# Loading the edge features of a group apart from the five other words of its rows

## What was changed

In layer 0 the features get a semaphore of their own for each buffer, on which only the transposes wait; the rows' semaphore now counts the rest alone (16 instead of 32 a group), and POOL and VectorE wait on that. The rest of group g is loaded under the conditions of before except that of the transposes. Behind it in SyncE's program comes the load of the features of group g+1: it waits for the transposes of group g-1, whose buffer it takes, and for the gathers of the first half of group g-1, where before it waited for the gathers of all of that group and for its selections. The first three groups' features are loaded behind their rests.

```diff
-        s_e = [signals("rows0 rows1" + (" zero" if n else "") + (" tr tc m1 hid w prod" if n != 2 else ""), n) for n in range(4)]
+        s_e = [signals("rows0 rows1" + (" zero" if n else " ef0 ef1") + (" tr tc m1 hid w prod" if n != 2 else ""), n) for n in range(4)]
...
+                def group_of(g):
+
+                    return src[:, bass.ds(g, 1), :].rearrange("p g (t c) -> p (g t) c", t=GT)
+
+                def features(g, q):
+
+                    wait(sp, S["tr"], g - 1)
+                    wait(sp, S["arrived_tiles"], g * 2 - 3)
+                    sp.dma_start(rows_a(q)[0].rearrange("p (t c) -> p t c", t=GT), group_of(g)[:, :, 0:A_SH]).then_inc(S[f"ef{q}"].sem, 16)
+
                 def body(g, half, q):
 
                     if not L.compact:
                         wait(sp, S["arrived_tiles"], g * 2 - 2)
                     wait(sp, S["sel"], g * 2 - 2)
-                    if L.mlp:
+                    if L.mlp and not L.rowsA:
                         wait(sp, S["tr"], g - 1)
                     if L.rowsA:
-                        one = src[:, bass.ds(g, 1), :].rearrange("p g (t c) -> p (g t) c", t=GT)
-                        ef, rest = rows_a(q)
-                        sp.dma_start(ef.rearrange("p (t c) -> p t c", t=GT), one[:, :, 0:A_SH]).then_inc(S[f"rows{q}"].sem, 16)
-                        sp.dma_start(rest, one[:, :, A_SH:A_W]).then_inc(S[f"rows{q}"].sem, 16)
+                        sp.dma_start(rows_a(q)[1], group_of(g)[:, :, A_SH:A_W]).then_inc(S[f"rows{q}"].sem, 16)
...
                 for g in range(2):
                     body(g, 0, g)
+                    if L.rowsA:
+                        features(g, g)
...
                 for g in range(2, GROUPS):
                     body(g, g // 2, g % 2)
+                    if L.rowsA and g == 2:
+                        features(g, g % 2)
+                    if L.rowsA and g + 1 < GROUPS:
+                        features(g + 1, 1 - g % 2)
...
-                        wait(pool, S[f"rows{q}"], (g // 2 + 1) * 32)
+                        wait(pool, S[f"rows{q}"], (g // 2 + 1) * 16)
...
-                    wait(dve, S[f"rows{q}"], (half + 1) * (32 if n == 0 else 16))
+                    wait(dve, S[f"rows{q}"], (half + 1) * 16)
...
-                    wait(pe, S[f"rows{q}"], (half + 1) * (32 if n == 0 else 16))
+                    wait(pe, S[f"ef{q}" if n == 0 else f"rows{q}"], (half + 1) * 16)
```

## What the kernel has to compute

```python
h = jnp.maximum(_layernorm(x, axis=-1), 0.0)
# layer 0, for every edge
rhat = edge_attr / jnp.linalg.norm(edge_attr, axis=-1, keepdims=True)   # edge_attr_3
sh1 = SQRT3 * rhat
w = jax.nn.relu(edge_feature @ W_fc1) @ W_fc2                           # edge_attr_64
w0, w1, w2, w3, w4 = jnp.split(w, [64, 128, 160, 192], axis=-1)
xs = s[dst]
xv = v[dst]
out0a = w0 * xs
out0b = w3 * (jnp.einsum('emi,ei->em', xv, sh1) * INV_SQRT3)
out1a = (w1 * xs)[:, :, None] * sh1[:, None, :]
out1b = w2[:, :, None] * xv
out1c = w4[:, :, None] * (jnp.cross(xv, sh1[:, None, :]) * INV_SQRT2)
tp = jnp.concatenate([out0a, out0b, ...], axis=-1)
agg = jax.ops.segment_sum(tp, src, num_segments=N) / DENOM
```

## Where the time went without the edit

| what | value |
|---|---|
| time, median of 3 runs | 5686.32 us |
| profiled execution: its time, its span | 5679.22 us, 5677.6 us |
| layer 0's gathers, first and last start | 1127.4 and 2301.1 us |
| the gathers' number and duration (min, median, max) | 880; 940, 947, 1203 ns |
| 1600 to 1900 us: PE, VectorE, ScalarE, POOL busy | 288.24, 220.22, 181.03, 216.22 us |
| the same stretch: granted PE clock, DMA share | 1.00, 0.43 |
| chain that ended last, over the whole span | issue 27%, POOL 26%, PE 12%, DMA 8% |

### Its profile

The page is one execution under the profiler, slowest core; times in us unless marked ns, Lnnn a source line. Parts: engine busy times, 40 slices in busy tenths (PEclk is TensorE's granted clock), DMA queues, the critical chain, the costliest instruction groups (busy, mean ns, idle before and its releaser), DMA issues.

```text
span 5677.6 us, 105248 instructions
## 1 busy us (share of the span) xinstructions
PE 4346.9 (77%) x24426; PEld 3353.5 (59%) x24426; DVE 3528.0 (62%) x11475; ACT 3413.1 (60%) x14606; POOL 4008.2 (71%) x4336
## 2 busy tenths in 40 slices
PE   7795122099999999979999998555556788888998
PEld 5553011066666666867788887444444576667777
DVE  8896000177777777657778887333333477777888
ACT  0000000065655655468889997677778777788896
POOL 5777777777777777467777775777777657777775
PEclk8897555599999999989999998555555699999999
DMA  9625453144444444123333332333333223333332
GB/s 315 181 76 120 112 122 88 50 89 90 89 88 91 89 88 88 37 72 79 79 80 81 80 81 54 79 78 80 79 81 80 64 62 79 78 80 80 80 80 55
DMA packets 632976, 504.26 MB, mean 89 GB/s; under 512 B 424231, under 2 KB 538342, under 8 KB 630455
## 3 DMA queue, kind: packets, MB, share of 16 engines
q0 software_dynamic: 183824, 307.52, 21.6%
q1 hardware_dynamic: 430566, 156.52, 12.1%
q10 hardware_dynamic: 17984, 33.56, 1.6%
HBM read 400.41 MB, written 96.88 MB: 88 GB/s over the span
## 4 chain that ended last, share of the span: by engine, by line
issue 27%; POOL 26%; PE 12%; DMA 8%; DVE 5%; DVEq 1%; SPq 0%; POOLq 0%; ACT 0%; ACTq 0%
POOL gath L948 18%; POOL gath L926 8%; DMA gath<-table,rows 5%; DMA gath<-table,acc 3%; PE bank L1931 3%; PE bank L1985 2%; PE bank L1935 2%; DVE acc L1516 2%; PE bank L1937 1%; PE bank L1909 1%; PE bank L1977 1%; DVE work L1529 1%; DVE work L1532 1%; DVE work L1550 0%; DVEq L1516 0%
## 5 line engine op out<-in xcount | busy, mean ns | idle before, releaser
L948 POOL DMA_INDIRECT gath<-table,acc x2346 | 2224.4, 948 | 818.7 <-issue 682.0
L1108 ACT ACTIVATE sel<-acc,rows 128x32 f32<-128x32 f32 x10560 | 2293.1, 307 | 469.6 <-DVE acc L1507 469.2
L1516 DVE TENSOR_TENSOR acc<-acc,bank 128x160 f32 (+1 forms) x3520 | 1211.6, 344 | 920.9 <-PE bank L1931 575.5
L1935 PE MATMUL bank<-work,sel 128*128 128x160 f32 (+1 forms) x5280 | 1400.9, 347 | 143.7 <-DVE acc L1516 133.1
L1937 PE MATMUL bank<-work,sel 128*128 128x160 f32 x5280 | 1156.6, 301 | 0.0
L1935 PEld LDWEIGHTS bank<-work,sel 128*128 128x128 f32 x5280 | 839.7, 190 | 435.2 <-issue 411.3
L926 POOL DMA_INDIRECT gath<-table,rows x880 | 844.2, 959 | 336.8 <-issue 233.9
L1909 PE MATMUL bank<-w,work 64*128 64x224 f32 (+2 forms) x5280 | 924.5, 370 | 71.7 <-DVE work L1532 54.7
L781 POOL DMA_INDIRECT rows_a<-acc x782 | 755.7, 966 | 282.7 <-issue 237.3
L1937 PEld LDWEIGHTS bank<-work,sel 128*128 128x128 f32 x5280 | 915.1, 191 | 45.8
L1931 PE MATMUL bank<-gath,sel 128*128 x1760 | 571.4, 500 | 419.0 <-POOLq L934 365.4
(11 more groups left out here) (288 smaller groups left out, 3641.1 us busy)
## 6 DMA issues: line engine op xcount, KB each, us to landing
rows<-rows_b SPq DMA_DIRECT2D x330, 128.0 KB
gath<-table,acc POOLq DMA_INDIRECT x2346
rows_a<-acc ACTq DMA_DIRECT2D x1, 30360.0 KB, 103.0
rows<-rows_a SPq DMA_DIRECT2D x110, 256.0 KB
acc<-in_rows_a SPq DMA_DIRECT2D x34, 793.5 KB, 7.4
rows_b<-gath SPq DMA_DIRECT2D x16, 896.0 KB, 10.5
gath<-table,rows POOLq DMA_INDIRECT x880
acc<-in_rows_b SPq DMA_DIRECT2D x34, 368.0 KB, 3.8
```

The source lines that it names most:

```text
L948: pool.indirect_dma_start(gath_all[:, u, :], None, table_dram[n][:, :], bass.IndirectOffsetOnAxis(ap=index[:, k:k + 1], axis=0)).then_inc( ...
L1108: i = act.activation(sel[q][:, t, at:at + BIN], hot, ACT.Copy, scale=e[:, k:k + 1])
L1516: dve.tensor_tensor(sums, sums, bank(6 + b, P, 256 * h, 256 * h + L.width), ALU.add).then_inc(S["fl"].sem, 1)
L1935: pe.matmul(out, sel[qv][:, t, 96:224], work[:, a + NF:a + NF + L.width], start=True, stop=False, skip_group_check=True)
```

## Measured

The edit hardly moved the run time (-0.34%).

| | before | after |
|---|---|---|
| time, median of 7 runs each | 5675.21 us (5672.41 to 5687.12) | 5659.12 us (5650.48 to 5663.51) |
| profiled execution: time, span | 5679.22, 5677.6 us | 5651.99, 5650.1 us |
| layer 0's gathers, first to last start | 1127.4 to 2301.1: 1173.7 us | 1126.3 to 2276.3: 1150.0 us |

The ratio of the two is 0.9966, 95% interval 0.9957 to 0.9975: faster by 0.34%, about 19 us; the two medians lie 16 us apart. Of the 27.5 us between the two profiled spans, 23.7 lie in layer 0's stage.

The account below looks back on a forecast made before the run. The prediction took layer 0's edge stage to be bound by POOL's gathers, with PE almost full too. From 5686.32 us it took 20 us for product waits and 5 for landing waits, 25 in all: 5661 us, range 5638 to 5688.

Parts of the forecast that it names:

- the transposes' wait: Layer 0, PE: transposes wait 0.30 us a group for the row load; sending features ahead removes at most 33 us.
- who ended POOL's waits: Layer 0, POOL: waits for products that free gather buffers, 6.8 us above the floor per 400; about 20 us gained.
- the landing waits: Layer 0, POOL: waits for a gather to land, 26 us, should shrink by perhaps a fifth, 5 us.
- strongest case for slower: Layer 0: features meet undisturbed gathers, landing waits double from 26 to 52 us, about 5710 us; slower given chance 0.07.

## Review

### Why the time fell, and where the prediction missed

**Outcome and sum.** 0.34% or 19 us faster was measured (16 us between the medians of seven runs), 25 us forecast. The way and the rough size came, the mechanism that carried most of it did not, so the size owes much to luck. That 5659.12 us lies within 2 us of the forecast 5661 is luck too: the forecast was counted from 5686.32 us, and seven runs put the kernel before at 5675.21.

**Main cause.** In layer 0 the gathers on POOL set the pace, 880 of them in groups of eight at 1.25 us each, with three under way. A row load sent while a gather is being made delays that gather's landing or the next one's, and POOL stands still at the third gather behind the late one. Features and rest together left during the second gather of a group, which then took 3.33 us from start to landing, against 2.87 us in a run without feature loads; the fifth and sixth gathers stood 42.5 us above their pace over the stage. With the features half a group away the second gather lands after 2.79 us, and the fifth and sixth stand 6.3 us; the sixth now lands after 3.07 us instead of 2.60, and the next group's first gather takes on 18.8 us. Those two differences, 36.2 less and 18.8 more, make 17.4 of the stage's 23.7 us. Another 4.0 us lie in a shorter making of the third gather (1.01 us instead of 1.05), whose cause was not found, and 1.9 us at the second gather. That the landings are what costs is shown by letting one more gather be under way, so that a late landing stops nobody: the kernel before then takes 5616.21 us and the changed one 5611.76 us, a gap of 4.5 us where there were 16 between the medians.

**Step that failed: the transposes' wait.** The prediction said that TensorE's transposes wait 0.30 us a group for their features, and that removing this gives 20 of the 25 us through products that come earlier. With the features' semaphore split off and the loads left at their old moment, that wait fell from 11.1 to 2.4 us per 400 us of the trace and the kernel took 5675.40 us, ratio 1.0004. With the waits gone and the features a group ahead, but sent behind the rest, half of the gain was missing. It was a real wait, but removing it gained no time that the runs can show. The likely reading, not tested by itself, is that it lay in the shadow of POOL's: while POOL stands for a landing, TensorE has the time to spare.

**Reading that failed: who ended POOL's waits.** The 20 us rested on waits that the profile put down to VectorE's products (13.4 us per 400). The timeline shows those products finished at least 10 us before the gather that was said to wait for them. The slack could have been read from the trace before. What ended the waits was a landing: 85 of 107 fifth gathers stood, and all 85 started 0.8 us after the landing of the second. So the landing waits were larger than the rows that bore that name. The Trainium skill, DMA: Bandwidth & Descriptors, section "Issuing engines are not separate DMA queues", says that DMAs started by the scalar, sync or gpsimd engine run on the same 16 DMA engines and interleave. The traces agree in that SyncE's 256 KB of features hold up POOL's gathers: without the feature loads POOL was idle 298.2 us instead of 317.7.

**Term mis-sized: the landing waits.** POOL's waits for a gather's landing were put at 26 us for the stage, of which a fifth, 5 us, would go. With the waits wrongly put down to products and the "issue" waits counted, POOL's excess at the fifth and sixth gather alone was 42.5 us, and the net gain from landings there and at the first was 17.4 us.

**Side that did come, smaller.** The prediction's strongest case for slower was that the features would meet undisturbed gathers at their new place, double the landing waits from 26 to 52 us and bring the kernel to 5710 us. They do meet them: 19.4 us at the first gather of the groups, against 1.9 us with no features loaded. But that is less than the 35 us that they cost beside the rest, and so the sum is a gain. Sent directly behind the rest of the group before, so in the order rest, features, they cost 22 us and the kernel took 5663.33 us, ratio 0.9984.

**What stays open.** With three gathers under way, holding the transposes back, so that TensorE stood 12.1 us per 400 us of the trace for it, cost 0.26%, and by the trace it came as POOL's waits at the first gather; with four under way it cost 0.06%. With three under way the sixth gather lands 3.24 us after its start with the transposes held back, instead of 3.07, and the way from TensorE to this later landing was not found. The last 4.5 us between before and after with four under way are within the runs' uncertainty; of the 5.0 us that the stage's two traces differ by, 3.2 lie at the fourth gather, behind the longer making of the third.

### What to carry to other kernels

Before a wait is priced, check that the releaser which the profile names had not long been done: compare its end with the waiting instruction's start, and look for the other thing waited for. A wait on an engine that is nearly full can be worth nothing, as here, while the engine that sets the pace stands for something else. Where a chain of small gathers with a fixed number under way shares the DMA engines with larger loads, move or split the loads for a small gain, or allow one more gather under way, which gave 1% here against 0.34% for the move; the two together gave hardly more than the second alone (0.9896 against 0.9899).

### What the runs showed of the hardware

- A load of 256 KB and one of 20 KB, both in short runs of 256 and 20 bytes, delay the landing of the gathers beside them by as much as order and moment decide: 35 us over 107 groups with the features first, 22 us with the rest 0.56 us ahead of them, about 17.5 us (19.4 - 1.9) with the features half a group away.
- A gather under the usual load lands 2.6 us after its start. In the making while both loads leave, features first, it takes 3.33 us; with the features alone, 3.07 us; with the 20 KB alone, 2.87 us.
- The third gather of a group takes 1.05 us to make on average, the others 0.95, in the kernel before as well as with no features loaded (1.048); after the change it is 1.009. It is not an even lengthening: in the kernel before 52 of the 110 third gathers take over 1 us and no other gather does. What lengthens them was not tried.
